# Linear attention: the bias product runs over 128 rows, one of ones and 127 of zeros, in place of one row

### What does this kernel compute?

```python
qn = _ln(query, g1, b1)
q = jax.nn.relu(_phm(qn, qA, qS, qb))
k = jax.nn.relu(_phm(key_raw, kA, kS, kb))
v = _phm(val_raw, vA, vS, vb)
...
kv = jnp.einsum('nld,nlm->ndm', k_, v)
z = 1.0 / jnp.maximum(jnp.einsum('nld,nd->nl', q_, k_.sum(axis=1)), eps)
attn = jnp.einsum('nld,ndm->nlm', q_, kv) * z[..., None]
...
attn = attn + qn
out = _ln(attn, g2, b2)
return _phm(out, oA, oS, ob) + out
```

### What does the change do?

The tile of ones becomes a tile whose first row is one and whose other 127 rows are zero. The bias product takes all 128 rows of this tile and all 128 rows of the bias tile (which holds the bias in every row). The result is the same sum. GpSimd sets the tile to zero first and its first row to one later.

```diff
-                ones = sl("ones", P, P)
+                first_row = sl("first_row", P, P)
...
-                        te.matmul(PS[:, bank, :], ones[0:1, :], over(d_bias[0:1, m4, :], 1, [1, 4, D]), start=True, stop=False, skip_group_check=True)
+                        te.matmul(PS[:, bank, :], first_row[:, :], over(d_bias[:, m4, :], 1, [P, 4, D]), start=True, stop=False, skip_group_check=True)
...
+                    G.step(gp.memset(first_row[:, :], 0.0))
...
-                    gp.memset(ones[:, :], 1.0).then_inc(pready)
+                    gp.memset(first_row[0:1, :], 1.0).then_inc(pready)
+                    gp.wait_ge(pready, 1)
```

### Where does the old version spend its time?

One profiled execution on the slowest core, in us unless ns is written; L12 is line 12 of the kernel. 1 busy time (PEld: TensorE's weight loads), 2 busy tenths in 40 slices (PEclk: granted clock), 3 DMA queues, 4 the chain that ended last, 5 costly groups with the idle time before them and its releaser, 6 DMA issues. The chain is left out here.

```text
span 4145.5 us, 159706 instructions
## 1 busy us (share of the span) xinstructions
PE 3791.3 (91%) x67305; PEld 2643.7 (64%) x67305; DVE 2998.6 (72%) x6173; ACT 2593.4 (63%) x4984; POOL 2693.0 (65%) x2315
## 2 busy tenths in 40 slices
PE   7897876999999999999999769999999999999997
PEld 5565543766666667676766436666666666676665
DVE  6675667777777777777777367777777777777773
ACT  4463443766667676666676336666766676766664
POOL 2193684776766767777777147767676767676773
PEclk9898887999999999999999769999999999999998
DMA  4000000333323333333233003333333233332222
GB/s 102 2 1 1 1 1 21 93 79 81 89 64 93 78 79 79 75 86 82 72 91 78 24 0 93 78 84 78 76 81 86 66 89 79 78 90 68 70 69 52
DMA packets 276305, 270.35 MB, mean 65 GB/s; under 512 B 131202, under 2 KB 174730, under 8 KB 275594
## 3 DMA queue, kind: packets, MB, share of 16 engines
q1 hardware_dynamic: 275594, 260.13, 25.2%
HBM read 51.57 MB, written 1.05 MB: 13 GB/s over the span
## 5 line engine op out<-in xcount | busy, mean ns | idle before, releaser
L1506 PE MATMUL PS<-l_wqkv,XNT 128*128 128x512 f32 x768 | 386.8, 626 | 0.8 <-issue 0.8
L1500 PE MATMUL PS<-l_wqkv,XNT 128*128 128x512 f32 x768 | 382.8, 621 | 0.5 <-issue 0.3
L1493 PE MATMUL PS<-l_wqkv,XNT 128*128 128x512 f32 x768 | 369.7, 604 | 4.1 <-ACT XNT L1703 2.5
L1668 ACT ACTIVATE l_sq<-PS 128x512 f32<-128x512 f32 x384 | 226.1, 596 | 196.0 <-PE PS L1500 156.0
L1668 ACT ACTIVATE m_sq<-PS 128x512 f32<-128x512 f32 x384 | 226.0, 596 | 194.0 <-PE PS L1500 156.4
L1947 POOL TENSOR_TENSOR m_Pm<-m_Pm,m_rs 128x1024 f32<-128x1024 f32 x96 | 182.7, 1903 | 228.7 <-DVE m_rs L1808 228.7
L1947 POOL TENSOR_TENSOR l_Pm<-l_Pm,l_rs 128x1024 f32<-128x1024 f32 x96 | 182.7, 1903 | 225.6 <-DVE l_rs L1808 225.6
L1795 DVE TENSOR_TENSOR l_QR<-PS,l_rot 128x512 f32<-128x512 f32 x192 | 131.8, 687 | 161.6 <-ACT l_sq L1668 161.6
L1795 DVE TENSOR_TENSOR m_QR<-PS,l_rot 128x512 f32<-128x512 f32 x192 | 131.8, 687 | 158.2 <-ACT m_sq L1668 158.2
L1826 DVE TENSOR_TENSOR XN<-PS,XN 128x128 f32<-128x128 f32 x192 | 56.1, 292 | 258.5 <-PE PS L1552 257.9
L1942 POOL TENSOR_TENSOR m_QR<-m_QR,m_UQ 128x1024 f32<-128x1024 f32 x96 | 227.7, 2372 | 20.1 <-DVE m_UQ L1798 20.1
(11 more groups left out here) (405 smaller groups left out, 11188.5 us busy)
## 6 DMA issues: line engine op xcount, KB each, us to landing
l_V<-l_Vt SPq DMA_DIRECT2D x576, 128.0 KB
m_V<-m_Vt SPq DMA_DIRECT2D x576, 128.0 KB
l_V<-l_Vt SPq DMA_DIRECT2D x384, 64.0 KB
m_V<-m_Vt SPq DMA_DIRECT2D x384, 64.0 KB
l_wqkv<-l_wqkv_dram SPq DMA_DIRECT2D x144, 128.0 KB, 2.4
l_rot<-l_rot_dram SPq DMA_DIRECT2D x48, 256.0 KB, 4.3
l_wo<-l_wo_dram SPq DMA_DIRECT2D x24, 256.0 KB, 3.6
l_w<-l_w_dram SPq DMA_DIRECT2D x12, 341.0 KB
```

Of the source, the lines that this page charges most:

```text
L1493: te.matmul(PS[:, b, :], tile_T(n), weights(n, b * 512, (b + 1) * 512), start=True, stop=True).then_inc(q_pr)
L1500: te.matmul(PS[:, 2 + b, :], tile_T(n), weights(n, INNER + b * 512, INNER + (b + 1) * 512), start=True, stop=True).then_inc(k_pr)
L1506: m = te.matmul(PS[:, r, :], tile_T(n), wv, start=True, stop=True)
L1668: ac.activation(sq[:, c, b * 512:(b + 1) * 512], PS[:, 2 * c + b, :], ACT.Square).then_inc(sq_out)
```

### What were the times without the change?

| what | value |
|---|---|
| median of 3 runs | 4148.89 us (4132.82 to 4240.24) |
| profiled execution | 4147.29 us, span 4145.5 us, mean granted clock 0.956 |
| PE busy in the span | 3791.3 us (91%) |
| the stage in the trace | 2348 to 2453 us |
| VectorE starts the attention of units 0 to 3 | 2374.20, 2389.53, 2409.54, 2430.47 us |
| bias products (line 1189) | 32 passes, 31.2 us |

### Faster or slower?

Change in run time: -0.53%.

The changed kernel took 4119.87 us (median of 6 runs) against 4145.02 us for the kernel before; the ratio is 0.9947, with a 95% interval of 0.9931 to 0.9964. The ratio makes it faster by about 22 us, the medians by 25.15 us; both are well inside 2%. The profiled execution took 4119.71 us with a span of 4117.9 us.

The account below looks back on a forecast made before the run. The prediction took TensorE's half clock to bound the 105 us stage of a 4145.5 us span until VectorE limits. Savings of 3, 4, 7, 7 and 2 us made 23 us; it forecast 4127 us, range 4110 to 4149.

Parts of the forecast that it names:

- That the clock would rise: Linear-attention stage: 128 rows stream in the time of one, and TensorE gets 2.4 GHz from the first two projections on.
- one short stretch at the full clock: Kernel before, linear-attention stage: the bias product takes 1.12 us in one short full-clock stretch, 2.07 us at 1.2 GHz.
- That gaps or zeros would keep it low, the rival: Gaps between projections, or zero rows not counting, hold the stage at 0.50; up to 1 us lost, 4150 us; no separate chance.
- The sum of TensorE's work, 36 us: TensorE's saving in the stage: 15 us on 16 bias products, as much on real products, about 6 on transposes.
- What shows in the end, 23 us: Stage time saved: 3 us ahead of VectorE's first unit, 4, 7 and 7 in the intervals, 2 in the tail.
- The step that VectorE takes over as the limit: Between VectorE's units: savings stop once VectorE limits, with about 11 us of work in a unit of 15.3 us.

### Why was the prediction right, and which terms were off?

The main cause of the gain is TensorE's clock in the linear-attention stage. The stage adds each bias by a product of a row of ones with the bias row. When that product spans one row of the array, the clock granted over the stage was 0.54 in the trace of the kernel before (0.50 is 1.2 GHz, 1.00 is 2.4 GHz; 0.59 and 0.65 in two other one-row traces), and 0.50 in a stretch where TensorE was busy 9.20 us in 10. When the same product spans 128 rows, the clock over the stage is 0.77, the same 208 passes take 45.13 us in place of 72.14, and the stage takes 83.69 us in place of 105.05. With the product alone put back to one row, and the new tile and memsets kept, the kernel took 4140.9 us, level with the 4144.5 us of the kernel before in the same comparison, against 4119.87 us with 128 rows. With 32 and 64 rows it took 4137.55 and 4143.11 us.

**That the clock would rise: right.** The prediction said that 128 rows cost the time of one and that the clock would be 2.4 GHz from the first two projections on. The bias product took 1.12 us at the full clock with one row and 1.12 to 1.13 us with 128, in both cases just after a wait. The first one after the stage's start still took 2.07 us, the second 1.02 us. The clock did not stay up, though: it fell after a gap in the middle and in the tail. The Trainium skill ("TensorE: Matmul & The Clock Gate", "Why this matters for your kernels") says that a product over 32 rows takes the time of one over 128; at one level of the clock these traces agree for a product just after a wait, with 1.12 us for 1 and for 128 rows. What follows is even sooner with 128 rows: at a granted clock of 1.00 it was 1.86 us from the start of one projection to the next, and 2.14 us with 64 rows or one, and only with 128 rows were the next weights loaded while the bias product streamed. The prediction had nothing for this; for 16 projections it is an estimated 4.5 us of TensorE's time at most.

The prediction also spoke of one short stretch at the full clock in the kernel before. There were two, with bias products of 1.12 us at 2391.38 and 2431.78 us; so the clock with one row was less steadily low than it took it to be.

**That gaps or zeros would keep it low, the rival: wrong.** With zeros in both operands of the 127 added rows the stage took 83.71 us at a clock of 0.77, as with the change, and the kernel 4126.15 us. With the bias products left out altogether, TensorE was idle more often, and in a stretch where it was busy 4.08 us in 10 it had 0.98 of the full clock; that kernel took 4120.16 us. The Trainium skill ("TensorE: Matmul & The Clock Gate", "What's actually happening") has the clock gate follow how busy the engine has been recently. The traces agree only if busy is not the profile's busy time: 9.20 us in 10 with one-row streams had 0.50. They do agree in the gaps: after 4.99 idle us the changed kernel's bias product took 2.07 us again.

**The sum of TensorE's work, 36 us: too large.** It supposed every pass at the full clock. The measured drop is 72.14 - 45.13 = 27.0 us. The passes at the start, after the 4.99 us gap and in the tail stay at the lower level; term by term, with each pass counted in full even where two overlap, the bias products went from 31.2 to 21.6 us (9.6 saved, forecast 15), the real products from 31.4 to 19.8 (11.6, forecast 15) and the transposes from 12.9 to 8.7 (4.2, forecast 6).

**What shows in the end, 23 us: about right, with errors that cancel and some luck.** The estimates were 3 us before VectorE's first unit, 4, 7 and 7 in the intervals between its units and 2 in the tail. The two traces give 4.88, 4.42, 4.56, 8.56 and -1.06, together 21.36 us. The step that VectorE takes over as the limit held: it was busy 9.47 us in 10 in the first unit's stretch, while TensorE was busy 5.84. The luck is in the starting point: the forecast was worked out from the longest stage of the three one-row traces, and against the second trace of the same kernel (95.46 us) the stage gained 11.77 us, not 21.36.

Two things ate part of the gain, as the traces show it. TensorE's third round waited 4.99 us for a copy on ScalarE, which stood behind a normalisation that itself waited for VectorE; then the clock dropped. And VectorE's small steps take longer when they meet GpSimd's long ones. Before, that happened in the second unit; now it happens in the second and in the last. The last unit after the change:

```profile
2410.15 0.29 DVE L1277 TENSOR_TENSOR d_dots<-d_dots,d_turn 128x128 f32<-128x128 f32 x1
2410.16 1.41 POOL L1373 TENSOR_TENSOR d_an<-d_an,d_gain 128x512 f32<-128x512 f32 x1
2410.48 1.17 DVE L1278 TENSOR_TENSOR d_den<-d_dots 128x64 f32<-128x64 f32 x1
2411.62 1.11 PE L1185 MATMUL PS<-ident,d_an 128*128 128x128 f32 x4 [5.32 <-POOL d_an L1373]
2411.64 1.26 POOL L1375 TENSOR_TENSOR X<-X,d_an 128x512 f32<-128x512 f32 x1
2411.68 1.28 DVE L1279 TENSOR_SCALAR d_den<-d_den 128x64 f32<-128x64 f32 x1
```

and the same unit's two steps in the kernel before:

```profile
2434.04 0.22 DVE L1278 TENSOR_TENSOR d_den<-d_dots 128x64 f32<-128x64 f32 x1
2434.30 0.20 DVE L1279 TENSOR_SCALAR d_den<-d_den 128x64 f32<-128x64 f32 x1
```

The two steps took 2.45 us beside GpSimd and 0.42 us without it. The Trainium skill ("SBUF — State Buffer", "Who interferes with whom") has the two engines share a port pair; where both need it, the one that issued first holds it for its whole instruction. The lines fit that: VectorE's two steps end at 2411.65 and 2412.96 us, just after GpSimd's at 2411.57 and 2412.90. Neither term was in the forecast, and no run took one of them away, so what each cost is not shown.

**Still open.** The traced stage of the kernel before is the long end of a scatter: three traces with the one-row product had 105.05, 95.46 and 91.96 us, and less 83.69 that is a gain of 8 to 21 us in the stage. The medians differ by 25.15 us, and the ratio gives 22. So more than half of the kernel's gain may lie outside the stage. It went with the rows of the product too, as the kernel with one row and the new tile was level with the kernel before, but how is not explained: from the stage's end to the end of the span the kernel before took 1692.27 us in one trace and 1698.20 in the other, and the changed one 1686.50, while the same change with zeros in both operands had 1689.78. Nor is it known whether all 128 rows are needed: with 64 rows the kernel showed no clear gain (4143.11 us against 4145.31 for the kernel before in the same comparison), and nothing between 64 and 128 was tried.

### What carries over to other kernels?

A product over few rows of the array, such as a row of ones that brings in a bias, is as long as one over 128 rows, and more: it can keep the clock of everything around it at half for much of a stage. Where a stage shows TensorE busy nearly all the time and a granted clock of 0.50, look at the partition count of its passes; padding the rows with zeros up to 128 cost no streaming time here (up to 32 or 64 it brought no clear gain), and without the product the stage was shorter still (77.92 us), though the kernel was not (4120.16 us). Then price the gain by the intervals of the engine that takes over: here 27.0 us of TensorE time became 21.4 in the traced pair. And take more than one trace before trusting a stage's length when its clock moves between the two levels.

### What was not expected of the hardware?

- Half the rows brought nothing that could be measured: 64 rows gave 4143.11 us (ratio 0.9991, 0.9979 to 1.0002), 128 rows 4119.87.
- While a product over 64 rows or one streamed, the weights of the next 128-row product were not loaded; while one over 128 rows streamed, they were. From projection to projection that was 2.14 against 1.86 us at a granted clock of 1.00.
- The clock in a stage with one-row streams varies between executions of one kernel. The unchanged kernel's stage was 105.05 us at 0.54 in one trace and 95.46 us at 0.59 in another. The times show it too: the kernel with one row and the new tile ran from 4127.41 to 4156.15 us, and five of the changed kernel's six executions from 4119.09 to 4120.93 us.
- Rows of pure zeros in both operands count for the clock as rows with zeros in one: stage 83.71 us with them, 83.69 us with the bias in the streamed rows.
